# Row maxima of the 32-head attention in the projections' PSUM bank, and all low halves of its probabilities on GpSimd

### Which function is being tuned?

```python
def _L1_attn_ref(hidden_states, W_attn, b_attn, W_proj, b_proj):
    N_HEAD = 32                      # S = E = 256, D = E // N_HEAD = 8
    qkv = hidden_states @ W_attn + b_attn
    q, k, v = jnp.split(qkv, 3, axis=-1)
    ...
    scores = jnp.einsum('bhqd,bhkd->bhqk', q, k) / jnp.sqrt(jnp.float32(D))
    scores = jnp.where(causal, scores, jnp.float32(MASKED_BIAS))
    scores = scores + alibi * m
    probs = jax.nn.softmax(scores, axis=-1)
    attn = jnp.einsum('bhqk,bhkd->bhqd', probs, v)
    ...
    return attn @ W_proj + b_proj
```

### Which lines change?

The row maxima mx1 move from SBUF to the first 16 columns of the misc bank. So that they and the other uses of the bank do not overwrite each other, TensorE waits ahead of such a use for the split of the step before it, and VectorE waits ahead of max1 for the release of that use. The low half of the probabilities' last 512 elements moves from VectorE to GpSimd, as a second instruction behind the first.

```diff
+AT1_STEP = {_m: min(_w, 15) for _w in AFTER_AT1 for _m in AFTER_AT1[_w] if _m[0] in MISC_KINDS}
...
-        mx1 = small_at(16).rearrange("p (k n) -> p k n", k=2)
...
         misc = bank[2]
+        mx1 = misc[:, 0:16].rearrange("p (k n) -> p k n", k=2)
...
                 def misc_begin(key):
                     wait(misc_free, MISC[key] - 1)
+                    if key in AT1_STEP:
+                        wait(m_ready, AT1_STEP[key] + 1)
...
                     wait(lo_pool, w + 1)
-                    wait(lo_dve, w + 1)
...
                     wait(lo_pool, w - 1)
-                    wait(lo_dve, w - 1)
                     nc.scalar.activation(p1[:, w % 2, :], turned, ACT.Exp).then_inc(a_exp.handle, 1)
...
                             wait(pv_mm, w - 1)
-                            wait(at_hi, 2 * w + 1)
-                            nc.gpsimd.tensor_tensor(p1l[:, y, 0:1024], p1[:, y, 0:1024], p1h[:, y, 0:1024],
-                                                    ALU.subtract).then_inc(lo_pool.handle, 1)
+                            for n, (a, b) in enumerate(((0, 1024), (1024, 1536))):
+                                wait(at_hi, 2 * w + n + 1)
+                                last = nc.gpsimd.tensor_tensor(p1l[:, y, a:b], p1[:, y, a:b], p1h[:, y, a:b],
+                                                               ALU.subtract)
+                            last.then_inc(lo_pool.handle, 1)
...
                 def max1(w):
 
                     y = w % 2
+                    if w == 0:
+                        wait(ce_read, 2 * J0)
+                    for key in AFTER_AT1.get(w - 1, []):
+                        if key in AT1_STEP:
+                            wait(misc_free, MISC[key])
                     wait(a_mm, 2 * w + 1)
...
-                def p1_lo(w):
-                    y = w % 2
-                    wait(pv_mm, w - 1)
-                    wait(at_hi, 2 * w + 2)
-                    nc.vector.tensor_tensor(p1l[:, y, 1024:1536], p1[:, y, 1024:1536], p1h[:, y, 1024:1536],
-                                            ALU.subtract).then_inc(lo_dve.handle, 1)
...
                         max1(u)
-                    if 0 <= u - 2 < W1G:
-                        p1_lo(u - 2)
```

More of the change, by code:

```diff
@@ L571, in build @@
         lo_pool = signal("lo_pool", W1G, base=280)
-        lo_dve = signal("lo_dve", W1G, base=310)
         pv_mm = signal("pv_mm", W1G, base=340)
```

### Where does the old version spend its time?

One profiled execution on the slowest core, in us unless ns is written; L12 is line 12 of the kernel. 1 busy time (PEld: TensorE's weight loads), 2 busy tenths in 40 slices (PEclk: granted clock), 3 DMA queues, 4 the chain that ended last, 5 costly groups with the idle time before them and its releaser, 6 DMA issues.

```text
span 2853.6 us, 71711 instructions
## 1 busy us (share of the span) xinstructions
PE 2435.1 (85%) x22617; PEld 1818.8 (64%) x22617; DVE 2223.3 (78%) x5896; ACT 1657.1 (58%) x5029; POOL 1522.1 (53%) x1932
## 2 busy tenths in 40 slices
PE   3698888888888988989889898898888888888987
PEld 2367665676655856667666676667665676655866
DVE  7787787878778796877878768787787877778686
ACT  3684457745477364863658545684457735477364
POOL 2583347834487244852458524684347833487244
PEclk7899999999999999999999999999999999999999
DMA  6100100001000100001000010000100001000110
GB/s 234 71 5 8 47 6 17 5 15 43 5 14 5 31 28 17 1 9 31 24 17 5 5 36 19 17 5 5 48 7 17 5 9 50 6 13 5 29 30 9
DMA packets 60843, 68.08 MB, mean 24 GB/s; under 512 B 6505, under 2 KB 53226, under 8 KB 60043
## 3 DMA queue, kind: packets, MB, share of 16 engines
q1 hardware_dynamic: 60430, 63.07, 7.1%
HBM read 46.20 MB, written 16.85 MB: 22 GB/s over the span
## 4 chain that ended last, share of the span: by engine, by line
PE 46%; DVE 21%; issue 13%; POOL 9%; ACT 6%; DVEq 1%; POOLq 0%; ACTq 0%
PE banks L734 11%; PE banks L736 11%; PE banks L735 11%; POOL arena L1286 5%; DVE small L1504 3%; PE banks L792 2%; ACT arena L1160 2%; PE banks L991 2%; ACT arena L1143 2%; POOL arena L1302 1%; DVE hf L1379 1%; PE banks L748 1%; DVE arena L1390 1%; DVE arena L1415 1%; DVE xs L1380 1%
## 5 line engine op out<-in xcount | busy, mean ns | idle before, releaser
L1344 POOL TENSOR_TENSOR farena<-farena 128x256 f16<-128x256 f32 x352 | 240.0, 685 | 497.5 <-ACT farena L1231 497.5
L1286 POOL TENSOR_SCALAR arena<-arena,small 128x128 f32<-128x128 f32 (+1 forms) x516 | 396.8, 780 | 97.3 <-DVE small L1430 97.2
L1335 POOL TENSOR_TENSOR arena<-arena 128x1024 f16<-128x1024 f32 x128 | 273.5, 2136 | 310.0 <-ACT arena L1176 309.8
L735 PE MATMUL banks<-htl,whi 128*128 128x256 f16 x1536 | 427.9, 279 | 0.0
L736 PE MATMUL banks<-hth,wlo 128*128 128x256 f16 x1536 | 427.7, 278 | 0.0
L734 PE MATMUL banks<-hth,whi 128*128 128x256 f16 x1536 | 427.3, 278 | 0.0
L1222 ACT ACTIVATE farena<-banks 128x256 f32<-128x256 f32 x352 | 134.7, 383 | 315.8 <-PE banks L736 261.6
L1302 POOL TENSOR_TENSOR arena<-arena 128x384 f32<-128x384 f32 x262 | 262.3, 1001 | 45.2 <-DVE arena L1403 45.2
L1169 ACT ACTIVATE arena<-banks 128x1536 f32<-128x1536 f32 x128 | 185.6, 1450 | 168.1 <-PE banks L999 167.9
L1160 ACT ACTIVATE arena<-arena,small 128x128 f32<-128x128 f32 (+1 forms) x516 | 279.2, 554 | 0.0
L734 PE MATMUL banks<-whi,hth 128*128 128x512 f16 (+2 forms) x652 | 224.4, 351 | 29.1 <-PEq L585 29.1
(11 more groups left out here) (223 smaller groups left out, 8140.4 us busy)
## 6 DMA issues: line engine op xcount, KB each, us to landing
arena<-in_wall_dram SPq DMA_DIRECT2D x16, 730.0 KB, 6.3
gate<-gates_dram SPq DMA_DIRECT2D x32, 256.0 KB, 3.5
stacks<-vl SPq DMA_DIRECT2D x48, 128.0 KB, 2.9
qst<-stacks SPq DMA_DIRECT2D x128, 48.0 KB
kst<-stacks SPq DMA_DIRECT2D x128, 48.0 KB
xin<-in_x_dram SPq DMA_DIRECT2D x18, 256.0 KB, 2.7
stacks<-q1h SPq DMA_DIRECT2D x32, 128.0 KB, 2.4
out_dram<-xs SPq DMA_DIRECT2D x16, 256.0 KB, 2.6
```

The source lines that it names most:

```text
L735: nc.tensor.matmul(dst, lhs[0], rhs[1], start=False, stop=False, skip_group_check=skip)
L1286: nc.gpsimd.tensor_scalar(a, a, ri0[:, y, 2 * t + k:2 * t + k + 1], None, ALU.mult).then_inc(p_norm.handle, 1)
L1335: nc.gpsimd.tensor_tensor(p1l[:, y, 0:1024], p1[:, y, 0:1024], p1h[:, y, 0:1024], ALU.subtract).then_inc(lo_pool.handle, 1)
L1344: nc.gpsimd.tensor_tensor(fl[:, z, :], fa[:, (n - 1) % 3, :], fh[:, z, :], ALU.subtract)\
```

### What were the times without the change?

| | |
|---|---|
| time, median of 3 runs | 2851.96 us (2850.18 to 2858.47) |
| profiled execution | 2855.7 us, span 2853.6 us |
| PE busy | 2435.1 us (85%) |
| DVE busy | 2223.3 us (78%) |
| ACT busy | 1657.1 us (58%) |
| POOL busy | 1522.1 us (53%) |
| granted TensorE clock | 0.958 of full |
| chain that ended last | PE 46%, DVE 21%, issue 13%, POOL 9%, ACT 6% |

### What did the forecast say?

The prediction took one loop through VectorE and TensorE to set the pace in the second attention's 16 steps. Per pair, -5 + 4.5 + 1.5 = +1 us, times 8 is +8 us: 2860 us, within 2832 to 2884.

### Faster or slower?

Run time went up by 1.1%.

| | before | changed |
|---|---|---|
| time, median | 2851.07 us (2848.88 to 2858.47, 4 runs) | 2883.63 us (2880.14 to 2886.31, 4 runs) |
| ratio | 1 | 1.0107, 95% interval 1.0092 to 1.0122 |
| profiled execution | 2855.7 us, span 2853.6 | 2880.14 us, span 2878.0 |

A forecast was written before the change was run, and what follows sets the result against it.

The forecast's parts named there:

- What the waits cost: Seven misc-bank uses per pair start only after the previous step's split: 0.1 to 1.4 us lost each, together about 4.5 us.
- The term that was furthest off: Nine steps without a projection: nearer 0.3 us from the split's wait plus 0.1 from the subtraction, 3.6 us per pair.
- The split's wait for GpSimd: First split instruction, median 440 ns against 193 elsewhere, read as waiting for GpSimd; maxima in PSUM save about 0.25 us per step.
- The 0.1 us for reading PSUM twice: Split of the maxima: reading them from PSUM twice costs an estimated 0.1 us per step, taken off the gain.
- VectorE's subtraction in the shadow of the turn: Subtraction L1522 leaves VectorE but lies mostly beside the transposition; add_max could start at about 1391.3 instead of 1391.44: 0.1 us.
- GpSimd's second subtraction: GpSimd's added 1.07 us is hidden by its slack; VectorE's remaining SBUF operations wait longer, 1 to 2 us per pair.
- The sum: Per pair: -5 from gains, +4.5 from delayed bank uses, +1.5 from GpSimd, giving +1 us; times 8, +8 us.
- The way to the other side: Most of the seven delays already hidden behind VectorE, only gains of 5 us per pair remain: 2812 us; faster had 0.36.

### Why the change came out slower than forecast, and which terms were wrong

The main cause of the measured 32 us: in the changed kernel each of the seven other uses of the shared bank waits for the split of the maxima and stands in TensorE's order ahead of the turn of those same maxima, so the projection, which ran beside the split, now lies between the split and the turn. Behind the projection to k the turn started 2.03 us after the split's end instead of 1.13. With TensorE's waits taken out of the changed kernel, by keeping the maxima of those seven steps in SBUF, the time fell by 40 us to 2843.3, 0.4% below the kernel before.

The forecast was 2860 us, 8 us slower, within 2832 to 2884. Measured were 2883.6 us: the side was right, the change four times as large, and the time only 0.4 us inside the upper end of the range. The chances were 0.42 for slower and 0.36 for faster, so the side was little more than an even call.

- **What the waits cost.** The prediction said that the seven uses lose 0.1 to 1.4 us each, 4.5 us per pair or 36 us, because TensorE's other work now starts only after the split. The mechanism was right. Put alone into the kernel before, the waits cost 50 us, which is 6.3 us per pair; TensorE's half alone cost 29 us there, and the changed kernel without it was 40 us faster, on either side of the estimate. In the changed kernel the seven steps behind a bank use grew by 4.3 us per pair, with what the split gained in them already taken off; the forecast for them was 4.5 lost and 1.4 gained, 3.1.
- **The term that was furthest off.** The prediction gave each of the nine steps without a bank use a gain of 0.4 us, 3.6 us per pair, "where the wait is longest". In the kernel before, the first half of the split took 0.19 to 0.20 us in four of these nine, as it does when it waits for nothing, and 0.50 to 0.69 in the other five (medians over the eight pairs): four steps had no wait to lose. Seven of the nine gained 0.9 us per pair together.
- **VectorE's half of the waits.** It had no price. VectorE waits there for its own release, and that looked free; added to TensorE's half in the kernel before it cost 21 us. About 11 of them are four places per pair where the maxima no longer start under the end of the instruction ahead, 0.92 us after its start instead of 0.59. Some 8 more lie in two steps in which the granted TensorE clock fell: one of them took 3.90 us at full clock and 4.99 to 5.14 at 0.66 to 0.71. The changed kernel has the same four places, but the second part is mostly absent: the step that took 4.99 to 5.14 us takes 3.66 there, at full clock in all eight pairs. What VectorE's waits cost in the changed kernel was not measured.
- **The split's wait for GpSimd.** The prediction read the 440 ns as waiting for GpSimd and expected PSUM to free it. So it was: all 128 fell to 191 to 196 ns, and with the maxima put back into SBUF the longest was 1170 and the time rose by 96 us. The Trainium skill has this in its page "SBUF — State Buffer", section "SBUF: two separate sides": a GpSimd instruction that reads SBUF and a VectorE instruction with two SBUF inputs take a shared pair of ports in turn, each for its whole instruction. By that rule the trace agrees: the split ended 0.05 us after GpSimd's subtraction when both its inputs lay in SBUF.
- **The 0.1 us for reading PSUM twice.** Wrong, and of little weight: both halves take 193 ns from PSUM, and from SBUF, where nothing held them, 193 and 195.
- **VectorE's subtraction in the shadow of the turn.** The prediction gave 0.1 us per step for its leaving VectorE, since it lay beside the turn (in one step it took 0.69 us from 1390.83, where the split ended at 1390.84). Little came of it: with the subtraction left divided but the bank and its waits in, the kernel took 2889.3 us, ratio 1.0112 against 1.0107, and the intervals overlap. VectorE's busy time fell by 121 us, and its waiting for the turn rose by 79.
- **GpSimd's second subtraction.** Its length was put at 1.07 us; both together take 3.25 us, 1.12 more than 2.13. Its harm was put at 1 to 2 us per pair; where the rows show it, in the layer norm, it was 0.8, so long as the maxima lie in PSUM. With them in SBUF and no added waits the same move alone cost 44 us.
- **The sum.** The forecast was +1 us per pair; 32 us, 4.0 per pair, were measured. By place, the steps behind a bank use stand at +4.3 where +3.1 was forecast, and the rest at -0.1 (0.9 gained, 0.8 lost in the layer norm) where -2.1 was forecast (3.6 gained, 1.5 lost to GpSimd). So of the missing 3 us about 1 lies in the steps with the waits and about 2 in the gains of the rest, which were counted in four steps where the split waited for nothing.

The way to the other side was that most of the delays were hidden behind VectorE and the time fell to 2812 us. It is out: the steps behind a bank use grew from 38.5 to 42.8 us per pair.

### What carries over to other kernels?

Before a small tile is moved into a buffer that others use in turns, list what each new wait puts in front of what in the waiting engine's program order: a projection of 1.5 us that must wait for a result and stands ahead of that result's only reader made its step 1.0 us longer here (5.42 to 6.46 us), though its own data was there early. A wait of an engine for itself is not free where instructions overlap. Before a gain is multiplied by a number of steps, read in how many of them the wait is there at all; a median over all hides it. Where two parts of a change help each other, measure all four corners: with the added waits in, the low halves on GpSimd cost 75 us with the maxima in SBUF (2904.8 to 2979.6 us) and nothing measurable with them in PSUM (2889.3 and 2883.6). And compare the granted clock step by step before a difference is called a knock-on.

### What did the runs show of the hardware?

- A VectorE instruction on eight elements per partition with both inputs in SBUF took up to 1.17 us beside GpSimd's work and 0.19 without it; the same with one input in PSUM took at most 196 ns in all 128 cases.
- VectorE got its turn between two GpSimd instructions that follow each other at once. In the changed kernel without TensorE's waits, at a split whose maxima lie in SBUF:

```profile
1352.45 3.25 POOL L1336 TENSOR_TENSOR arena<-arena 128x1024 f16<-128x1024 f32 x2 [4.93 <-ACT arena L1176]
...
1353.99 0.65 DVE L1519 SCALAR_TENSOR_TENSOR mcols<-small,modt 128x8 f16<-128x8 f32 x1
1354.67 1.08 DVE L1522 SCALAR_TENSOR_TENSOR mcols<-small,mcols 128x8 f16<-128x8 f32 x1
```

  The first half ends at 1354.64, about 2.13 us into GpSimd's work, where its first instruction ends; the second half then waits for the second one, to 1355.75, and GpSimd ends at 1355.70. Two dependent instructions on VectorE so waited for two on GpSimd.
- A VectorE instruction that follows another without a wait started some 0.09 us before the end of the one ahead (0.59 us after the start of one of 0.68 us); with a wait on it, it started 0.24 us after the end.
- The same step of the same kernel took 3.90 us at TensorE's full granted clock and 4.99 to 5.14 us at 0.66 to 0.71. With TensorE's half of the waits alone this clock never fell there, and with VectorE's half added it fell in six of eight pairs: an added wait on VectorE changed TensorE's clock here.
